# Edge attributes of two groups above each other in 128 partitions, with two 64-row products per group

### Which function is being tuned?

```python
def _egnn_conv(x, src, dst, edge_attr, W_msg, W_edge, W_root, b):
    msg = x[src] @ W_msg + edge_attr @ W_edge          # edge_attr: (53125, 32)
    agg = jax.ops.segment_max(msg, dst, num_segments=x.shape[0])
    agg = jnp.where(jnp.isneginf(agg), 0.0, agg)
    return agg + x @ W_root + b
...
c1 = jax.nn.leaky_relu(_egnn_conv(X, src, dst, edge_attr, W1_msg, W1_edge, W1_root, b1))
c2 = jax.nn.leaky_relu(_egnn_conv(c1, src, dst, edge_attr, W2_msg, W2_edge, W2_root, b2))
```

### What was edited?

The attributes of two neighbouring groups are placed above each other: the 64 rows of an even group in partitions 0 to 63, those of the odd group in partitions 64 to 127, with one DMA for the pair instead of two for each group. The weight tile gets two layers with high halves and low halves, each repeated in both partition halves, and each group has two products of 64 rows and 512 columns in place of one of 128 rows. The mask row of two groups comes with one load. The attribute buffer has 2 pairs in place of 3 groups, the mask buffer likewise. A pair is loaded when the group three before its even group is done. A small tile of counts (`need`) lies in an existing tile.

```diff
-        self.we, self.lane = sb("we", [AE, F], F16), sb("lane", [P, 1], F32)
+        self.we, self.lane = sb("we", [AE, 2, F], F16), sb("lane", [P, 1], F32)
...
-        v.tensor_copy(we[:, :], wf[:, :]).then_inc(self.s_we, 1)
+        v.tensor_copy(we[:, 0, :], wf[:, :]).then_inc(self.s_we, 1)
         v.wait_ge(self.s_we, 1)
-        v.tensor_tensor(we[64:AE, :], wf[64:AE, :], we[64:AE, :], ALU.subtract).then_inc(self.s_we, 1)
+        v.tensor_tensor(we[:, 1, :], wf[:, :], we[:, 0, :], ALU.subtract).then_inc(self.s_we, 1)
...
-        attr = sb("attr", [AE, AHEAD, GW], F16)
-        mk = sb("mask", [F, AHEAD, GW], BF16)
+        attr = sb("attr", [AE, 2, GW], F16)
+        mk = sb("mask", [F, 2, 2 * GW], BF16)
...
-        need = sb("need", [1, T], I32)
+        need = c["ends"][0:1, 1, :].bitcast(I32)
...
-                def load_group(i, g, width):
+                def load_pair(i, g):
                     n = i * GT + g
-                    k = n % AHEAD
-                    sp.wait_ge(s_msg, n + 1 + GT - AHEAD)
-                    for q in (0, AE // 2):
-                        sp.dma_start(attr[q:q + AE // 2, k, 0:width], halves_v[:, n * GW:n * GW + width]).then_inc(s_ea[k], 16)
-                    sp.wait_ge(s_scan, n + 1 + GT - AHEAD)
+                    k = n // 2 % 2
+                    whole = i < last_it or g < GT - 2
+                    sp.wait_ge(s_msg, n + 1 + GT - 3)
+                    for q in range(1 if whole else 2):
+                        at_edge = (n + q) * GW
+                        if whole:
+                            sp.dma_start(attr[:, k, :], halves_v[:, at_edge:at_edge + 2 * GW]
+                                         .rearrange("r (q e) -> q r e", q=2)).then_inc(s_ea[k], 16)
+                        else:
+                            width = LEFT if q else GW
+                            sp.dma_start(attr[q * AE // 2:(q + 1) * AE // 2, k, 0:width],
+                                         halves_v[:, at_edge:at_edge + width]).then_inc(s_ea[k], 16)
+                    width = 2 * GW if whole else GW + LEFT
+                    sp.wait_ge(s_scan, n + 1 + GT - 3)
                     sp.dma_start(mk[:, k, 0:width], c["mask_d"][:, n * GW:n * GW + width].to_broadcast([F, width])).then_inc(s_mk[k], 16)
...
-                        load_group(i, g, LEFT if i == last_it and g == GT - 1 else GW)
+                        if g % 2 == 0:
+                            load_pair(i, g)
...
-                    pe.wait_ge(s_ea[n % AHEAD], 32 * (n // AHEAD) + 32)
-                    pe.matmul(msg[0:F, k, :], we[:, :], attr[:, n % AHEAD, :], start=True, stop=False)
+                    if g % 2 == 0:
+                        parts = 1 if i < last_it or g < GT - 2 else 2
+                        pe.wait_ge(s_ea[n // 2 % 2], 16 * (n // 4) + 16 * parts)
+                    rs = slice(g % 2 * AE // 2, (g % 2 + 1) * AE // 2)
+                    for half in range(2):
+                        pe.matmul(msg[0:F, k, :], we[rs, half, :], attr[rs, n // 2 % 2, :], start=(half == 0), stop=False)
...
-                    v.wait_ge(s_mk[n % AHEAD], 16 * (n // AHEAD) + 16)
+                    v.wait_ge(s_mk[n // 2 % 2], 16 * (n // 4) + 16)
...
-                    v.tensor_tensor_scan(scanned[0:F, k, :], mk[:, n % AHEAD, :], msg[0:F, k, :],
+                    v.tensor_tensor_scan(scanned[0:F, k, :], mk[:, n // 2 % 2, n % 2 * GW:(n % 2 + 1) * GW], msg[0:F, k, :],
```

More of the change, by code:

```diff
@@ L71 @@
 ACCS = 4
-AHEAD = 3
 EARLY = 2 * FROM_POOL
@@ L1358, in edge_conv @@
         s_none, s_ends, s_need, s_gate = (sem(f"{tag}_{n}") for n in ("none", "ends", "need", "gate"))
-        s_ea, s_mk = ([sem(f"{tag}_{n}{k}") for k in range(AHEAD)] for n in ("ea", "mk"))
+        s_ea, s_mk = ([sem(f"{tag}_{n}{k}") for k in range(2)] for n in ("ea", "mk"))
         s_st = [sem(f"{tag}_st{k}") for k in range(2)]
```

### What does the profiler show before the change?

The page is one execution under the profiler, slowest core; times in us unless marked ns, Lnnn a source line. Parts: engine busy times, 40 slices in busy tenths (PEclk is TensorE's granted clock), DMA queues, the critical chain, the costliest instruction groups (busy, mean ns, idle before and its releaser), DMA issues. The chain is left out here.

```text
span 2036.8 us, 56918 instructions
## 1 busy us (share of the span) xinstructions
PE 1935.2 (95%) x23524; PEld 1892.8 (93%) x23524; DVE 1270.6 (62%) x3485; ACT 674.9 (33%) x1939; POOL 740.9 (36%) x762
## 2 busy tenths in 40 slices
PE   4589999999997999999989999999999999999988
PEld 3579889999996999999989999999999999999978
DVE  8955688888885788888876444444444443445545
ACT  6843422222222222222224332332333333234334
POOL 2367377777776677777771000000000000000000
PEclk9899999999998999999999999999999999999999
DMA  3045556666665666666660000000000000000001
GB/s 85 1 120 150 142 139 170 173 171 170 171 169 148 152 170 172 171 173 168 173 167 2 2 2 2 2 1 2 2 2 2 2 1 2 2 2 2 2 2 25
DMA packets 153145, 163.55 MB, mean 80 GB/s; under 512 B 43697, under 2 KB 141612, under 8 KB 152885
## 3 DMA queue, kind: packets, MB, share of 16 engines
q1 hardware_dynamic: 100493, 83.89, 15.7%
q0 software_dynamic: 20464, 32.18, 8.7%
q10 hardware_dynamic: 31928, 43.84, 6.1%
HBM read 100.90 MB, written 58.89 MB: 78 GB/s over the span
## 5 line engine op out<-in xcount | busy, mean ns | idle before, releaser
L1423 POOL DMA_INDIRECT conv_rows<-messages,idx_all x572 | 559.7, 978 | 207.5 <-issue 146.0
L1472 PE MATMUL c_taken<-rows,conv_hot 125*128 125x192 f16 x6500 | 572.4, 247 | 0.7 <-DVE conv_hot L1538 0.7
L1472 PEld LDWEIGHTS c_taken<-rows,conv_hot 125*128 125x128 f16 x6500 | 536.3, 98 | 1.5 <-DVE conv_hot L1538 1.1
L1724 PE MATMUL l_ps<-rows,counts 125*128 125x192 f16 x5625 | 466.2, 246 | 2.5 <-DVE rows L1828 2.5
L1724 PEld LDWEIGHTS l_ps<-rows,counts 125*128 125x128 f16 x5625 | 464.0, 98 | 3.0 <-DVE rows L1828 3.0
L1538 DVE TENSOR_SCALAR conv_hot<-head_offset_srcs 125x640 f16<-125x640 f16 x1300 | 375.2, 345 | 95.2 <-PE c_taken L1472 86.3
L1724 PE MATMUL l_ps<-conv_rows,counts 125*128 125x192 f16 x5000 | 414.0, 246 | 0.7 <-DVE conv_rows L1869 0.7
L1724 PEld LDWEIGHTS l_ps<-conv_rows,counts 125*128 125x128 f16 x5000 | 412.6, 98 | 0.9 <-DVE conv_rows L1869 0.9
L1860 DVE SCALAR_TENSOR_TENSOR l_uf<-l_ps,l_cf,l_wide 125x96 f32<-125x96 f32 x400 | 127.0, 318 | 318.0 <-ACT l_wide L1795 318.0
L1548 DVE TENSOR_TENSOR_SCAN c_scanned<-c_mask,c_scanned,c_msg 96x512 f32<-96x512 bf16 x208 | 265.0, 1274 | 39.9 <-PE c_msg L1461 29.2
L1601 ACT ACTIVATE c_back<-c_tr 128x384 f32<-128x384 f32 x208 | 102.2, 491 | 400.4 <-PE c_tr L1498 360.9
(11 more groups left out here) (297 smaller groups left out, 1767.3 us busy)
## 6 DMA issues: line engine op xcount, KB each, us to landing
running_max<-c_back ACTq DMA_DIRECT2D x208, 192.0 KB
c_attr<-attr_halves SPq DMA_DIRECT2D x412, 64.0 KB
c_mask<-segment_mask SPq DMA_DIRECT2D x206, 96.0 KB
conv_rows<-messages,idx_all POOLq DMA_INDIRECT x572
head_srcs<-sources SPq DMA_DIRECT2D x50, 160.0 KB
l0a_raw<-in_ea_t SPq DMA_DIRECT2D x50, 132.8 KB, 2.3
attr_halves<-l0a_hi SPq DMA_DIRECT2D x50, 66.4 KB, 2.1
attr_halves<-l0a_lo SPq DMA_DIRECT2D x50, 66.4 KB, 2.1
```

The lines of the kernel that those rows point to most:

```text
L1423: pool.indirect_dma_start(out=gat[:, i % 2, j, :], out_offset=None, in_=c["y_d"], in_offset=bass.IndirectOffsetOnAxis(ap=idx_all[:, i * IT ...
L1472: return pe.matmul(acc[:, (NB * i + j // 2) % ACCS, j % 2 * (2 * F):(j % 2 + 1) * (2 * F)], hot[:, slot + k, j * ET:(j + 1) * ET], y[:, t, :],
L1724: return pe.matmul(ps[:, bank, at_col:at_col + 2 * F], at[:, k, t * P:t * P + 128], u[hop % 2][:, k, :], start=(k == 0 and at_col == 0), s ...
```

### How long did it take before?

| | before |
|---|---|
| median of 3 runs | 2039.28 us (2038.2 to 2044.91) |
| the profiled execution's own time | 2038.56 us |
| its span | 2036.8 us |
| TensorE products busy | 1935.2 us (95%) |
| VectorE busy | 1270.6 us (62%) |
| ScalarE busy | 674.9 us (33%) |
| GpSimd busy | 740.9 us (36%) |
| granted TensorE clock, mean | 0.986 |

### Faster or slower?

The edit cost 4.5% of the run time.

The changed kernel takes 2130.96 us (median of 8 runs, 2127.27 to 2132.97) against 2037.74 us for the kernel before in the same comparison: ratio 1.045, 95% interval 1.0434 to 1.0465, some 93 us slower. The span of the profiled execution grew from 2036.8 to 2124.4 us.

The account below looks back on a forecast made before the run. The prediction took TensorE to bound both convolutions: 2039.3 us plus 208 x 0.22 = 45.8 us for the second products gave 2085 us, and a few us for row changes made 2088 us, expected between 2079 and 2120 us.

Parts of the forecast that it names:

- What bounds the kernel: Both convolutions: TensorE sets the pace, busy for 352.8 of 360 us and 330.7 of 340 us.
- The relief by fewer transfers: Attribute loads: half the bytes and transfers relieve engines nobody waits for; at most the 2.6 us of gather waits return.
- The extra weight layer: Weight tile: its added layer costs one short VectorE operation.
- The second product: TensorE, each of 208 groups: one more product of 512 columns costs 0.22 us, 45.8 us in all.
- The change between 128 and 64 rows: TensorE, around the attribute products: a few us of allowance, taking 2085 us to the forecast 2088 us.
- the rival: Attribute products: each row count waits for the other to run out, twice 0.16 us a group, 67 us; 1 in 4.
- the milder case: Same waits between row counts, only a third of their cost paid: about 2110 us, against 2152 us if nothing is hidden.

### Why was the prediction wrong?

**What bounds the kernel: right.** The prediction said that TensorE sets the pace in both convolutions. In the changed kernel TensorE is busy for 409.3 of 410.3 us of the first one, at a granted clock of 1.00, where it was busy for 361.3 of 364.6 us before.

**The relief by fewer transfers: right that it is worth nothing.** In the first convolution the DMA engines' share fell from 0.65 to 0.52, yet with the paired loads or with the old ones a kernel with two 128-row products for each group took the same, 2075.2 and 2075.3 us. Before the change no engine waited for attributes, and VectorE waited for masks for 3.3 us in all. The extra weight layer, priced at one short VectorE operation, added none: VectorE has 3485 instructions before and after.

**The second product: right in its size.** The prediction put it at 0.22 us for each of 208 groups. The kernel before with its product simply issued twice had a period of 3.69 us in place of 3.47. Its time rose by 34.5 us and not by 46, as other stretches got shorter (see what was given back, below).

**The change between 128 and 64 rows: this is the step that failed.** The prediction allowed about 3 us for it in the likeliest case, and gave one chance in four to products that must wait until those of the other row count have run out. A wait of this kind came, though shorter than that rival had it. With a single 64-row product in place of the single 128-row product (the low halves of the weights left out), so with the same number of products and columns, the kernel took 2083.9 us, 43 us more than before, and its period, the time from one group's attribute product to the next one's, rose by 0.26 us. With both products kept but given 128 rows (so that each group's sum also holds its neighbour's attributes) the time fell from 2131.0 to 2075.2 us. The main cause of the 93 us is therefore double, two terms of nearly one size: 0.22 us a group for the columns of the second product and 0.25 to 0.26 us a group for going to 64 rows and back. Their sum, 0.48 us for each of 208 groups, is the rise of the period from 3.47 to 3.95 us.

The rows show where the second term lies. The turning back, which stands ahead of the attribute product, hands over to a 64-row product in 0.42 us and not in 0.33; where a 64-row product stands alone it hands over to the first 128-row one with about 0.12 us on top of its columns (0.34 us against 0.22); and the first 128-row product holds the second back by another 0.04 us. In both places the weight load, which used to run ahead while the products before it still ran, starts only together with its own product: 82 us of waiting with no other engine behind it appeared at the identity product's weight load, most of it beside running products. The Trainium skill, TensorEngine Tiling (Array Packing), Key Properties, says that a change of the tiling mode drains TensorE, and the trace agrees in that products overlap less at both changes: 0.25 us for one change and back, with 208 of them in the kernel. What happens inside the array during it the trace doesn't show; the delay and the late weight loads are what is shown.

**The price of the rival was too high.** It took twice the tail of 0.16 us that a product runs past the next one's start, 67 us in all. The measured price is 0.25 us a group, or 52 us, and the period shows all of it, where the prediction took a third as the milder case (2110 us). 2085 + 52 = 2137 us would have been the sum. The range ended at 2120 us and so left out the full price of a rival that had one chance in four; the measured 2131 us lies outside.

The rows show which part of the tail is paid. The profile models the ends of products, so what follows compares modelled ends. Before the change the record of the attribute product ends 0.16 us after the identity product's start (400.91 and 400.75 us), and that of the turning back 0.17 us after the attribute product's (400.70 and 400.53). After it, the turning back's record ends 0.08 us after the 64-row product's start (401.72 and 401.64), and that of the 64-row pair 0.07 us after the identity product's (402.27 and 402.20). So each change loses 0.09 us of overlap and not 0.16. The first product behind each change is itself recorded as longer, 0.41 us against 0.38 and 0.26 against 0.22. Twice 0.09 plus 0.03 plus 0.04 are the 0.25 us.

**What was given back.** 208 x 0.48 us are 100 us, and the span of the profiled execution rose by 87.6 us. Part lies between the two convolutions. Windows there, from the last attribute product of the first to the first one of the second, before (52.0 us long) and after (45.7 us); each row gives TensorE's busy time and products first, and the granted clock, the DMA engines' share and GB/s last:

```profile
630.00:682.00 52.00, 38.30 (x327) 34.73 (x326) 26.53 (x76) 11.01 (x26) 29.34 (x32) 0.80 0.55 139
```

```profile
677.70:723.40 45.70, 35.30 (x328) 30.77 (x327) 25.99 (x76) 11.28 (x27) 19.90 (x21) 0.93 0.55 142
```

TensorE does the same 327 and 328 products there, at a mean granted clock of 0.80 before and 0.93 after, so a mix of its two levels (1.2 and 2.4 GHz) with less of the lower one, and its idle time fell from 13.7 to 10.4 us. That is 6 of the 12 us. Between 3 and 4 us more are waits inside the convolutions that became shorter: those of the turning back for VectorE's scan fell from 3.7 to 1.2 us there, those for gathered rows from 2.6 to 1.5. With the 128-row product issued twice the span rose by 37.6 us where 208 x 0.22 are 46; the stretch between the convolutions was 47.9 us long there, and so gave back 4 of the 8. The rest was not traced, all of this is read from one profile of each kernel, and why the clock between the convolutions was lower before was not tested.

### What carries over to other kernels?

Where TensorE is the bottleneck, half a matrix of rows saves no time on it: a 64-row product costs its full columns, and each stretch of 64-row products between 128-row ones costs another 0.25 us here. If products of 64 rows are wanted, put those over different row halves next to each other and few stretches of them into the kernel: the same four products, issued in one stretch for two groups, brought 2131 us down to 2060, though that is still 19 us above the kernel with one 128-row product (2040.8 us beside it). There they also wrote two PSUM banks; whether that is needed was not tested. Saved bytes count only where someone waits for them.

### What did the runs show of the hardware?

- One change from 128 to 64 rows and back cost 0.25 to 0.26 us (period 3.73 in place of 3.47 us), though the granted clock stayed at 1.00.
- Other row counts beside 128 showed no such cost. In the kernel before, the record of the turning back (96 rows) ends 0.17 us after the 128-row attribute product starts, as between two products of 128 rows (0.16), and the 125-row products behind the last identity product start 0.05 us after it, as identity products do after each other.
- A product of 64 rows and 512 columns takes no less time than one of 128 rows: a second one lengthened the period by 0.22 us in either case (3.73 to 3.95 and 3.47 to 3.69 us). Its own duration was 0.41 us directly behind the change of rows and 0.38 behind another 64-row product, the same as with 128 rows. The shortest, median and longest of each, first with 64 rows, then with 128 rows issued twice:

```profile
L1464 PE MATMUL c_msg<-c_attr,head_we x416: 376/394/413, 267.4 to 1133.4; 64*96 64x512 f16 x139
L1452 PE MATMUL c_msg<-c_attr,head_we x416: 377/380/383, 267.3 to 1083.2; 128*96 128x512 f16 x139
```

- Four 64-row products over two row halves and two PSUM banks took 0.57 us up to the next product, two over one half took 0.56. The Trainium skill, TensorE: Matmul & The Clock Gate, Part 3: Packing small matmuls, describes such products as running at the same time, and this run agrees.
